# Eight cores, four transformer layers: second batch's products moved ahead, mask work later, other order and fewer fillers in the lone attentions

## What was changed

Layer 0's attention: the second batch's K, x and Q products are made right after the first batch's four products, in banks of their own, and `EARLY` goes; its context is loaded before the first rows are filled and its strips are saved and loaded earlier; the rest of x comes in blocks, and their statistics are taken later. The key mask is converted and stored in the second batch instead of ahead of the first split of maxima. The constant rows lie in another buffer.

Lone attentions: values are multiplied two tiles and two (tiles 2 and 3 of the group before in step 1, tiles 0 and 1 of the group in step 3) instead of 1 and 2 in step 0, 3 in step 1, 0 in step 3; the turning of the next maxima stands ahead of the values of step 3; the last score of a step stands behind its turned scores; the fillers after every second score of the lead are 2 instead of 3, and those that open the steps of A1 and A3 are 2, 1, 2, 1 and then 0, 1, 0, 0 instead of 3, 3, 3, 2 and 0, 1, 1, 0. The lead stays 13, and `VALUE_FILL` is 0 everywhere.

```diff
+LEAD_FILL = {'A1': 2, 'A2': 2, 'AS': 2, 'A3': 2}
+MT_AT = {'A1': 3, 'A2': 3, 'A3': 3, 'AS': 1}
+VALUES_AT = {'A1': (((), ()), ((2, 3), ()), ((), ()), ((), (0, 1))), ... the same for A2, A3; 'AS': (((0,), ()), ((1,), ()))}
-FILL = {"A1": ((3, 3, 3, 2), (0, 1, 1, 0)), "A2": ((1, 1, 1, 1), (0, 0, 0, 0)), "AS": ((3, 3), (1, 1)), "A3": ((3, 3, 3, 2), (0, 1, 1, 0))}
+FILL = {'A1': ((2, 1, 2, 1), (0, 1, 0, 0)), 'A3': ((2, 1, 2, 1), (0, 1, 0, 0)), 'A2': ((1, 1, 1, 1), (0, 0, 0, 0)), 'AS': ((3, 3), (1, 1))}
-        rows_k, rows_q = prob[:, 1, 3, 0:SK], prob[:, 1, 3, SK:SK + S]
+        rows_k, rows_q = w_strips["A1"][:, :], w_strips["A2"][:, 0:S]
+        SECOND_BANKS = {"K": ps_t[2], "XT": ps_m, "Q": ps_t[0]}
-        EARLY = {(0, 0, 0): "K", (0, 0, 1): "XT", (0, 1, 0): "Q"}
...
 # transfers
             load_first()
+            load_context(1)
             sp.wait_ge(rows_filled, 2)
             fill_rows(0)
             load_q8()
             save_k("A0", Batch(0), 0, k_saved[0])
             save_q(Batch(0))
+            fill_rows(1)
             sp.wait_ge(strips_filled[0], 16 * 2)
             load_strips(Batch(0))
+            save_k("A0", Batch(1), 1, k_saved[1])
+            save_q(Batch(1))
...
 # GpSimd
             def first_attention():
-                ph, b0, b1 = "A0", Batch(0), Batch(1)
-                normalise_batch(b1)
-                set_values(1)
-
-                pool.wait_ge(mask_in, 16)
-                pool.tensor_scalar(mrow, mrow.bitcast(I32), 0.0, MASKED / 2, ALU.is_equal, ALU.mult).then_inc(mask_conv, 1)
+                ph, b0 = "A0", Batch(0)
                 for g in range(2):
                     split_maxima(ph, b0, g)
...
-                        if g == 0 and b == 0:
-                            split_first_k(b1)
-                            split_q(b1)
                         if g == 0 and b == 1:
-                            for blk in range(2, NBLK):
-                                first_power(blk)
+                            pool.wait_ge(mask_in, 16)
+                            pool.tensor_scalar(mrow, mrow.bitcast(I32), 0.0, MASKED / 2, ALU.is_equal, ALU.mult).then_inc(mask_conv, 1)
...
             set_values(0)
+            normalise_batch(Batch(1))
+            split_first_k(Batch(1))
+            split_q(Batch(1))
+            set_values(1)
...
 # TensorE, first attention
                 for what in ("K", "XT", "Q", "V"):
                     misc(what, ph, b0, FIRST_BANKS[what])
+                for what in ("K", "XT", "Q"):
+                    misc(what, ph, b0 + 1, SECOND_BANKS[what])
                 take_misc(bias_ready, 1)
...
-                                if b == 0 and (g, k, half) in EARLY:
-                                    misc(EARLY[(g, k, half)], ph, bt + 1)
...
 # TensorE, lone attentions
                     if n % 2:
-                        keep_clock(3, ps_t[0] if ph == "AS" else ps_m)
+                        keep_clock(LEAD_FILL[ph], ps_t[0] if ph == "AS" else ps_m)
...
                         open_pair(ph, bt, g, k)
-                        ahead = LEAD + 8 * g + 8 // steps * k
-                        for n in range(ahead, min(ahead + 8 // steps, 8 * NG)):
+                        ahead = LEAD[ph] + 8 * g + 8 // steps * k
+                        first = 8 // steps - 1
+                        for n in range(ahead, min(ahead + first, 8 * NG)):
                             scores(ph, bt, n // 8, n % 8)
                         own_transposed(ph, bt, g, k)
-                        if ph == "AS":
-                            late = () if not g else ((0, 1), ())[k] if g == NG - 1 else ((0,), (1,))[k]
-                        else:
-                            late = ((1, 2), (3,), (), ())[k] if g else ()
-                        for kt in late:
+                        if ahead + first < 8 * NG:
+                            scores(ph, bt, (ahead + first) // 8, (ahead + first) % 8)
+                        late, early = VALUES_AT[ph][k]
+                        if ph == "AS" and g == NG - 1:
+                            late = ((0, 1), ())[k]
+                        for kt in late if g else ():
                             values(ph, bt, g - 1, kt)
-                        if k == 3:
-                            for kt in (0, 1) if g == NG - 1 else (0,):
-                                values(ph, bt, g, kt)
-                        if k == steps - 1 and g + 1 < NG:
+                        if k == MT_AT[ph] and g + 1 < NG:
                             maxima_T(ph, bt, g + 1)
+                        for kt in (0, 1) if early and g == NG - 1 else early:
+                            values(ph, bt, g, kt)
...
 # VectorE
-                        if b == 0 and g:
-                            if g == 1:
-                                dve.wait_ge(x_loaded[1], 16)
-                            input_statistics(g)
+                        if (b, g) in ((0, 2), (1, 3), (3, 1)):
+                            blk = (b + 3) // 2
+                            dve.wait_ge(x_loaded[blk], 16)
+                            input_statistics(blk)
```

## What the kernel has to compute

```python
x = x + _L0_xattn_ref(_layernorm(x), ctx, ctx, ...)          # A0, all 8 batches
x = x + _L0_ffn_ref(_layernorm(x), ...)                      # F0, rounded to 16 and 8 bits
x = x + _L1_xattn_ref(_layernorm(x), ctx, ...)               # A1
x = x + _L1_ffn_ref(_layernorm(x), ...)                      # F1, 8 experts and a shared one
x = x + _L2_xattn_ref(_layernorm(x), ctx, ctx, ..., mask)    # A2, full mask
x = x + _L2_ffn_ref(_layernorm(x), ...)                      # AS (causal self-attention), F2 (8 experts)
x = x + _L3_xattn_ref(ctx, ctx, _layernorm(x), mask, ...)    # A3, key mask
x = x + _L3_ffn_ref(_layernorm(x), ...)                      # F3, 8 experts

# one attention
scores = einsum('bhqd,bhkd->bhqk', qh, kh) / sqrt(d_head)
attn = softmax(scores, axis=-1)
out = einsum('bhqk,bhkd->bhqd', attn, vh)
```

## The kernel as it stood

| | before |
|---|---|
| median of 3 runs | 589.92 us (589.5 to 590.85) |
| profiled execution, its own time | 589.04 us |
| its span, slowest core (core 4) | 587.2 us |
| spans of the 8 cores | 575.2 to 587.2 us |
| granted clock of the cores, mean | 0.945 to 0.989 |
| busy in the span: PE, DVE, ACT, POOL | 528.4, 364.8, 319.3, 159.7 us |
| chain that ended last, PE's share | 72% |

### Profiler output for the unedited kernel

One profiled execution on the slowest core, in us unless ns is written; L12 is line 12 of the kernel. 1 busy time (PEld: TensorE's weight loads), 2 busy tenths in 40 slices (PEclk: granted clock), 3 DMA queues, 4 the chain that ended last, 5 costly groups with the idle time before them and its releaser, 6 DMA issues.

```text
span 587.2 us, 11238 instructions; the slowest of 8 cores (575.2 to 587.2 us)
## 1 busy us (share of the span) xinstructions
PE 528.4 (90%) x4200; PEld 308.8 (53%) x4200; DVE 364.8 (62%) x926; ACT 319.3 (54%) x608; POOL 159.7 (27%) x342
## 2 busy tenths in 40 slices
PE   5649899999999999997789989999989989899995
PEld 2324555555555655553334349934444469353594
DVE  4637799897988888556868224267145256671343
ACT  2016678888888887845615545416632433165441
POOL 5233345334434422123021304011011313113040
PEclk9999899999999999999989599999999699996998
DMA  5817172736296380004240000070010000910000
GB/s 152 229 59 204 62 182 86 206 110 181 74 256 189 111 223 21 2 1 142 109 127 1 1 1 2 1 215 2 26 47 1 2 0 1 244 46 1 0 1 10
DMA packets 42401, 48.88 MB, mean 83 GB/s; under 512 B 6566, under 2 KB 26300, under 8 KB 42348
## 3 DMA queue, kind: packets, MB, share of 16 engines
q1 hardware_dynamic: 42348, 48.17, 28.7%
HBM read 35.11 MB, written 13.04 MB: 82 GB/s over the span
## 4 chain that ended last, share of the span: by engine, by line
PE 72%; DVE 10%; issue 7%; ACT 5%; DMA 2%; SPq 2%; POOL 2%; POOLq 0%; DVEq 0%; ACTq 0%
PE ps_av L1198 15%; PE ps_s L1128 13%; PE ps_t L1094 9%; PE ps_s L1521 5%; PE ps_t L1500 4%; DVE mx L1648 4%; PE ps_t L1180 3%; PE ps_t L1141 3%; PE ps_t L1224 2%; PE ps_t L1210 2%; PE ps_t L1229 2%; PE ps_t L1167 1%; PE ps_s L1500 1%; PE ps_t L1261 1%; ACT prob L862 1%
## 5 line engine op out<-in xcount | busy, mean ns | idle before, releaser
L1648 DVE TENSOR_REDUCE mx<-ps_s 128x1 f32<-128x512 f32 x320 | 203.5, 684 | 49.5 <-PE ps_s L1128 48.7
L862 ACT ACTIVATE prob<-ps_t 128x512 f32<-128x512 f32 x256 | 139.3, 598 | 29.0 <-PE ps_t L1141 27.0
L1128 PE MATMUL ps_s<-kst,qst 32*128 32x512 f32 (+2 forms) x384 | 125.3, 507 | 12.3 <-DVE mx L1648 9.8
L1198 PE MATMUL ps_av<-prob,vaug 128*32 128x256 f32 (+1 forms) x1472 | 107.5, 407 | 0.9 <-ACT avs L928 0.5
L1128 PEld LDWEIGHTS ps_s<-kst,qst 32*128 32x128 f32 x384 | 52.9, 191 | 80.1 <-issue 35.9
L1094 PE MATMUL ps_t<-ident_b 128*128 128x512 bf16 x262 | 76.9, 395 | 4.4 <-DVE own_veps L1604 4.4
L879 ACT ACTIVATE prob<-ps_t 128x1024 f32<-128x1024 f32 (+1 forms) x56 | 55.1, 994 | 42.6 <-PE ps_t L1180 42.6
L1141 PE MATMUL ps_t<-qmx,kst 32*128 32x256 f32 x512 | 71.0, 339 | 0.8 <-ACT prob L862 0.7
L710 POOL CAST mpart<-mx 128x8 bf16<-128x8 f32 x48 | 10.8, 226 | 197.4 <-DVE mx L1648 147.5
L1198 PEld LDWEIGHTS ps_av<-prob,vaug 128*32 128x32 f32 x1472 | 38.7, 113 | 31.6 <-issue 5.3
L1141 PEld LDWEIGHTS ps_t<-qmx,kst 32*128 32x128 f32 x512 | 43.4, 189 | 3.7 <-ACT prob L862 1.5
(11 more groups left out here) (288 smaller groups left out, 763.8 us busy)
## 6 DMA issues: line engine op xcount, KB each, us to landing
kst<-k_parts SPq DMA_DIRECT2D x32, 256.0 KB, 4.4
k_parts<-k_hi SPq DMA_DIRECT2D x22, 256.0 KB, 3.3
w_ffn<-in_F_w SPq DMA_DIRECT2D x18, 256.0 KB, 4.2
qst<-q_parts SPq DMA_DIRECT2D x32, 128.0 KB, 4.9
kst<-k_parts SPq DMA_DIRECT2D x3, 1024.0 KB, 5.5
k_parts<-k_lo SPq DMA_DIRECT2D x11, 256.0 KB, 4.0
ctxT<-in_ctxT SPq DMA_DIRECT2D x8, 256.0 KB, 3.4
q_parts<-q_hi SPq DMA_DIRECT2D x16, 128.0 KB, 2.4
```

The costliest lines, as they stand in the source:

```text
L862: nc.scalar.activation(dst[:, S * kt:S * kt + w], ps_t[TURN[unit(ph, g, n) % 8]][:, 0:w], ACT.Exp).then_inc(sig["exp_done"], 1)
L1128: pe.matmul(ps_s[bank][:, 0:nk], q_strips[strip, g, q * 128:(q + 1) * 128], kst[bt.parity][strip, g, 0:nk], start=True, stop=True).then_in ...
L1198: mm = pe.matmul(ps_av[32 * j:32 * j + 32, q0:S], vaug[p][:, kt, HG * g + j, :], prob[:, buf, j, S * kt:S * (kt + 1) - q0], start=(kt == 0 ...
L1648: dve.tensor_reduce(mx[:, buf, i:i + 1], src, AX.X, ALU.max, negate=True).then_inc(sig["max_done"], 1)
```

## A guess before measuring

The prediction took TensorE's own order to bound the kernel almost everywhere, each core running by itself. It summed 5 us from the start and 3 us from the lone attentions to 8 us: 582 us, range 574 to 589 us.

## Timing with the edit

Change in run time: -3.6%.

Against 590.38 us for the kernel before on the same chip, the changed kernel takes 569.61 us (569.05 to 570.02, 4 runs): ratio 0.9644, interval 0.9619 to 0.9669, or 20.8 us less. The forecast was 582 us, 574 to 589 us.

What follows compares the result with a forecast made beforehand.

Steps and rivals of the forecast that it cites:

- The low clock as a risk to come: Lone attentions: a stretch at the lower clock almost doubles TensorE's work; 4 us more in each gives about 598 us; slower 0.13.
- The sum of the work is unchanged: Lone attentions: values two and two and the later second score only let turned scores and exponentials go first; 3 us with fillers.
- Fillers: 40 fewer, at most 8.8 us, not all of it back: Lead and steps of the four lone attentions: 40 fillers fewer at 0.22 us each; TensorE soon waits for maxima instead.
- Fewer fillers might bring the clock down sooner: Lone attentions: if the clock falls sooner with fewer fillers, 16 us lost against 8 us gained, about 598 us.
- The start, 5 us: Layer 0's first group: later mask removes TensorE's 5.81 us wait, second batch's products move ahead of turned weights; 5 us saved.

## Looking back

### Why the prediction missed: the low clock was already in the time before

The main cause of the 20.8 us is the new order in the lone attentions (A1, A2, AS and A3, which handle one batch): values multiplied for two key tiles at a time, and the last score of a step, which waits for a maximum, behind the turned scores, which feed ScalarE's exponentials. With the order alone, all fillers and the old start kept, the kernel took 575.07 us against 590.32 us. It does two things. It shortens the four attentions by 4.2 us on cores at the full clock, and it ends stretches at the lower clock that had cost the slowest core of the profile before 13.4 us (5.69 in A1, 3.55 in AS, 4.16 in A3). In its four executions the spans of all cores lie between 569.7 and 574.6 us; before they were 575.2 to 587.2 us in the profiled one.

- **The low clock as a risk to come.** This is the step that failed. The prediction saw that sixteen value products took 1.07 us at one place of A1 and 1.93 us at another, and used it only for the way in which the kernel could get slower. But the 1.93 us were on the slowest core, which sets the time, while other cores ran the same order at 1.07 us: A1 took 52.66 us on that core and 46.97 us on the others. The spans of 575.2 to 587.2 us before held up to 12 us that a better order could win, and the sum left them out.
- **"The sum of the work is unchanged": fillers and order together were put at 3 us.** The term was too small even without the clock. On cores at the full clock all four attentions are 9.3 us shorter. The order alone brought 4.2 us and fewer fillers alone 2.8 us; together they brought 2.2 us more than that, since with the new order the fillers stood on the path more (5.0 us).
- **Fillers: 40 fewer, at most 8.8 us, not all of it back.** The last part was right: 2.8 us with the old order, 5.0 us with the new. The bound was taken a little low: six in a row that take 1.46 us are 0.24 us each and not 0.22, so 9.7 us for 40.
- **Fewer fillers might bring the clock down sooner.** With the old order the profiles point that way: with fewer fillers alone 6 of 8 cores lost 1.5 us or more in A1 and 6 in A3, where 1 and 2 did before, but 3 in AS where 4 did; that is one execution of each, and the time was 588.06 us against 590.32 us. With the new order it did not happen: no core lost over 1.2 us in A1, A2, AS or A3.
- **The start, 5 us.** The first part was as described: the wait of 5.81 us that GpSimd's mask conversion caused ahead of the first turned maxima went, the weights were turned 4.5 us later (2.4 us of it a longer wait for VectorE, 5.55 against 3.12 us), and by the third batch's K product 4.6 us were won. But at the end of layer 0's pipeline 1.6 us were left on average, and with the new start alone the kernel took 587.75 us against 590.32 us. On the four cores with a new stretch at the lower clock in 92 to 108 us the first lone attention began at 294.8 to 296.3 us, on the four others at 292.1 to 292.8 us, against 294.0 to 297.1 us before. What brings the clock down there is not shown.

That stretch, in the kernel after by stretch, core 2 and then core 0:

```profile
core 2: us, PE busy (x) PEld busy (x) DVE busy (x) ACT busy (x) POOL busy (x), PEclk, DMA share, GB/s
...
92.00:108.00 16.00, 15.56 (x166) 8.46 (x167) 14.02 (x29) 13.12 (x27) 7.60 (x16) 1.00 0.43 101
...
core 0: us, PE busy (x) PEld busy (x) DVE busy (x) ACT busy (x) POOL busy (x), PEclk, DMA share, GB/s
...
92.00:108.00 16.00, 14.62 (x120) 7.65 (x121) 11.94 (x28) 10.00 (x21) 5.06 (x13) 0.68 0.36 97
```

Core 0 does 120 matmuls in it, core 2 does 166.

How the order acts can be read in A1. Timeline of the kernel before, core 7, at the full clock: values, exponentials and the next turned scores of two steps.

```profile
318.51 1.07 PE L1198 MATMUL ps_av<-prob,vaug 128*32 128x256 f32 x16
318.62 1.02 ACT L879 ACTIVATE prob<-ps_t 128x1024 f32<-128x1024 f32 x1 [0.59 <-PE ps_t L1180]
...
319.84 0.72 PE L1180 MATMUL ps_t<-qmx,kst 32*128 32x256 f32 x4
...
320.50 0.64 PE L1198 MATMUL ps_av<-prob,vaug 128*32 128x256 f32 x8
320.61 1.02 ACT L879 ACTIVATE prob<-ps_t 128x1024 f32<-128x1024 f32 x1 [0.97 <-PE ps_t L1180]
```

Two tiles of values, 1.07 us, are most of what stands ahead of the second step's turned scores, and ScalarE idles 0.97 us ahead of its second exponential. In the kernel after, the turned scores of both steps come first, the two exponentials run in 2.00 us without a gap, and the values run under them. On a core at the full clock, ScalarE's idle time ahead of the exponentials of the lone attentions was 30.8 us before, 25.5 us with the order alone and 22.6 us in the whole change. Each half of the order had its place. With the values alone A1 and A3 gained 1.1 us each and no core lost over 1.2 us in them, but three cores still lost 7.5 us or more in AS, where that change does nothing, and the time was 584.63 us against 591.49 us. With the later score alone A1 and A3 stayed as they were, cores still lost in A1, AS and A3, and the time was 586.81 us against 591.49 us. In the whole change, putting the score of AS ahead again made six of eight cores lose there, and the time was 576.29 us against 590.06 us. Since the slowest core counts, ending the loss in one attention leaves the others': either half alone was worth under 1%, both together 2.7%.

Shown is that the order ends the losses; not settled is how: why the clock falls on one core and not on another that runs the same order, and why the later score alone did not keep it up in AS.

### What to carry to other kernels

Before summing up terms, compare the same stage on all cores: a stage that is longer on some cores, at a lower clock, is time that the metric already holds and that a change of order may win. Here fillers were no substitute for an order in which TensorE feeds the next engine first; with that order, taking them away gave 5.0 us and cost no loss of clock in the lone attentions. Where the slowest of several cores counts, two remedies for two stages can each look nearly worthless until both are in.

### What the runs showed of the hardware

TensorE's clock fell to its lower level without a long wait ahead of the fall. In A1 of the kernel before, core 4 was busy 3.61 of the 4.00 us ahead of the fall, with one wait of 0.39 us on a maximum, and then had a granted clock of 0.51 for 14 us; core 7 ran the same order with the same wait 0.5 us later at 1.00. In AS of the changed kernel with the score ahead of the turned scores, core 4 was busy 3.00 of the 4.00 us from 438 to 442 us, with waits of 0.61 and 0.39 us, and then fell to 0.50.

The Trainium skill, page "TensorE: Matmul & The Clock Gate", section "A second HAM failure mode: psum-queue depth-cycling", tells of a kernel whose short idle times between groups of matmuls make the clock swing between its two levels. The traces agree in that no wait over 0.61 us stood in either stretch ahead of the fall; that the short waits bring the fall is not shown, since core 7 had the same one and stayed at 1.00.

More filler work is not the same as a steadier clock. With the order of before and 3 fillers after every second score of the lead, 4 of 8 cores lost 3.6 to 6.4 us in AS; in the changed kernel, with the new order and 2 fillers, none lost over 0.1 us there.
